# The place weights of a deformable conv kept place first, token second

### Which function is being tuned?

```python
v = (x @ v_w + v_b).reshape(b_, h_, w_, G, C)
deform = (deform + prior) * jax.nn.sigmoid(scale) * MAX_SCALE
weights = (x @ qw_w + qw_b).reshape(b_, h_, w_, G, K)
samp = gather(y0, x0) * (wy0 * wx0)[..., None] + gather(y0, x0 + 1) * (wy0 * wx1)[..., None] \
     + gather(y0 + 1, x0) * (wy1 * wx0)[..., None] + gather(y0 + 1, x0 + 1) * (wy1 * wx1)[..., None]
out = jnp.einsum('bhwgkc,bhwgk->bhwgc', samp, weights)
```

### Which lines change?

The buffer `lane` becomes [x, token]: for each of 32 columns x the weights of 128 tokens in a row. The eviction writes each chunk turned, so that neighbouring x of a token land 128 floats (512 bytes) apart, and neighbouring tokens side by side; its source is read in the order in which it lies in PSUM. It leaves out the padding token at the end of the last chunk (256 elements instead of 288). The look-up reads 128 floats in a row. The buffer becomes 32 floats a partition smaller. Nothing else differs.

```diff
-        lane = part(STEPS * SLOTS * W)
+        lane = part(W * P).rearrange("p (x q) -> p x q", x=W)
...
-        lane3 = lane.rearrange("p (q w) -> p q w", w=W)
...
-                n = SLOTS * W
-                a.activation(lane[:, t0 * n:t1 * n], S1[(u * len(CHUNKS) + c) % 3][:, 0:(t1 - t0) * n], ACT.Copy)\
+                q0, q1 = t0 * SLOTS, min(t1 * SLOTS, P)
+                a.activation(lane[:, :, q0:q1].rearrange("p x q -> p q x"),
+                             S1[(u * len(CHUNKS) + c) % 3][:, 0:(q1 - q0) * W].rearrange("p (q x) -> p q x", x=W),
+                             ACT.Copy)\
                     .then_inc(*ev_s.step(f"c{c}"))
...
-                    ins = pe.matmul(LK[:, (u % 4) * P:(u % 4 + 1) * P], vblk[s][:, x_, :], lane3[:, 0:P, x_],
+                    ins = pe.matmul(LK[:, (u % 4) * P:(u % 4 + 1) * P], vblk[s][:, x_, :], lane[:, x_, :],
                                     start=(x_ == 0), stop=(x_ == W - 1))
```

### What did one profiled run look like?

How to read it: one execution, slowest core, us unless ns; L and a number is a source line. 1 busy time by engine, 2 the same in 40 slices (tenths; PEclk the granted TensorE clock), 3 DMA queues, 4 the chain that set the end, 5 groups by cost and what they waited for, 6 DMA issues and landing times.

```text
span 2469.3 us, 34337 instructions
## 1 busy us (share of the span) xinstructions
PE 2171.3 (88%) x13728; PEld 2026.3 (82%) x13728; DVE 1095.2 (44%) x1791; ACT 1173.2 (48%) x2430; POOL 152.2 (6%) x150
## 2 busy tenths in 40 slices
PE   4999999998999999899999989999967788778666
PEld 2999999988899998889999888999846677677555
DVE  5453343554344355433444533343125555546235
ACT  2554544544455455444545544454333566556232
POOL 1000000000010000001000000100010400101124
PEclk7899999998999999899999989999979799889678
DMA  5700000000000000000000000000041211212130
GB/s 104 214 7 5 12 1 1 1 16 5 5 20 1 1 1 16 5 5 19 1 1 9 1 1 1 7 1 1 10 123 41 72 42 52 60 39 74 41 107 28
DMA packets 129762, 70.98 MB, mean 29 GB/s; under 512 B 53682, under 2 KB 121849, under 8 KB 129604
## 3 DMA queue, kind: packets, MB, share of 16 engines
q1 hardware_dynamic: 124740, 58.86, 9.0%
q0 software_dynamic: 4864, 9.93, 1.2%
HBM read 40.76 MB, written 29.21 MB: 28 GB/s over the span
## 4 chain that ended last, share of the span: by engine, by line
PE 66%; ACT 21%; DVE 4%; issue 4%; POOL 1%; DMA 1%; POOLq 0%; ACTq 0%; DVEq 0%
PE LK L1228 37%; PE S L1216 11%; ACT arena L997 7%; ACT arena L986 5%; ACT arena L978 3%; PE S L1321 3%; PE RT L1405 2%; ACT arena L982 2%; PE S L1378 2%; PE PX L1334 1%; PE S L1397 1%; PE LK L1397 1%; ACT arena L1136 1%; PE OF L1334 1%; PE VX L1366 1%
## 5 line engine op out<-in xcount | busy, mean ns | idle before, releaser
L1228 PE MATMUL LK<-arena 128*128 128x128 f32 x4096 | 916.5, 398 | 26.5 <-ACT arena L997 25.2
L1228 PEld LDWEIGHTS LK<-arena 128*128 128x128 f32 x4096 | 844.0, 217 | 84.2 <-ACT arena L997 36.1
L654 DVE TENSOR_TENSOR arena<-arena 108x2560 f32<-108x2560 f32 (+1 forms) x128 | 386.9, 3023 | 880.6 <-PE S L1216 880.2
L1216 PEld LDWEIGHTS S<-arena 108*128 108x128 f32 x5504 | 639.5, 194 | 14.1 <-DMA b<-in_L_ffn_b 10.2
L1216 PE MATMUL S<-arena 108*128 108x96 f32 x5504 | 640.1, 277 | 11.8 <-DMA b<-in_L_ffn_b 10.0
L1008 ACT ACTIVATE arena<-LK 128x128 f32<-128x128 f32 x64 | 17.8, 278 | 797.2 <-PE LK L1228 797.2
L997 ACT ACTIVATE arena<-S 128x480 f32<-128x480 f32 (+1 forms) x576 | 323.3, 563 | 73.1 <-PE S L1216 73.0
L986 ACT ACTIVATE arena<-arena,small 108x640 f32<-108x640 f32 (+1 forms) x384 | 324.8, 893 | 0.0
L638 DVE TENSOR_TENSOR arena<-small,PX 108x1280 f32<-108x1280 f32 (+1 forms) x128 | 197.0, 1580 | 0.0
L528 POOL DMA_INDIRECT xbuf<-pay,slots x64 | 63.0, 984 | 2059.9 <-DVE pay L738 1716.4
L978 ACT ACTIVATE arena<-arena 108x1280 f32<-108x1280 f32 (+1 forms) x128 | 172.8, 1350 | 11.9 <-DVE arena L638 11.9
(11 more groups left out here) (204 smaller groups left out, 1947.7 us busy)
## 6 DMA issues: line engine op xcount, KB each, us to landing
arena<-vpad SPq DMA_DIRECT2D x320, 40.0 KB
xbuf<-first_row SPq DMA_DIRECT2D x1, 5330.0 KB, 29.8
arena<-xbuf SPq DMA_DIRECT2D x8, 650.0 KB, 8.8
vdr<-arena SPq DMA_DIRECT2D x32, 128.0 KB, 1.7
arena<-vdr SPq DMA_DIRECT2D x32, 128.0 KB, 3.0
xbuf<-first_row SPq DMA_DIRECT2D x1, 2706.0 KB, 25.6
arena<-xbuf SPq DMA_DIRECT2D x8, 330.0 KB, 6.0
ybuf<-arena SPq DMA_DIRECT2D x8, 320.0 KB, 2.5
```

Source lines behind the costliest of these rows:

```text
L654: v.tensor_tensor(left[h][0:ROWS, 0:b - a, :, :], apart[h][0:ROWS, 1, 0:b - a, :].unsqueeze(2).to_broadcast([ROWS, b - a, GS, H]), wm[0:RO ...
L1216: ins = pe.matmul(S1[k % 3][:, (t - t0) * n:(t - t0 + 1) * n], left[h][0:ROWS, t - a, :, :].rearrange("p g y -> p (g y)"), right[h][0:ROWS ...
L1228: ins = pe.matmul(LK[:, (u % 4) * P:(u % 4 + 1) * P], vblk[s][:, x_, :], lane3[:, 0:P, x_], start=(x_ == 0), stop=(x_ == W - 1))
```

### How fast was the old version?

| | |
|---|---|
| median of 3 runs | 2471.07 us (2468.38 to 2472.14) |
| profiled execution, its own time | 2471.13 us |
| its span | 2469.3 us |
| TensorE matmul busy | 2171.3 us, 88% |
| TensorE weight loads (overlap the matmuls) | 2026.3 us, 82% |
| ScalarE busy | 1173.2 us, 48% |
| VectorE busy | 1095.2 us, 44% |
| chain that ended last | PE 66%, ACT 21%, DVE 4%, issue 4% |
| of it, the look-up's matmuls (L1228) | 37% |

### Did it help?

New time over old: 0.919, so faster.

The changed kernel takes 2269.76 us (median of 4 runs, 2269.48 to 2270.64) against 2470.03 us before: a ratio of 0.919, 95% interval 0.917 to 0.921. It is faster by 200 us, less than half of the 432 us that were forecast, and outside the range.

A forecast was written before the change was run, and what follows sets the result against it. The prediction took the conv to end on TensorE, its look-ups bound by stepped reads with ScalarE idling through them: 2471 - 448 + 15 = 2038 us, range 2010 to 2150.

The forecast's parts named there:

- the look-up was bound by the step of its read: First layer's conv, 64 look-ups on TensorE: reading in a row takes 7.3 us instead of 14.30, saving 448 us.
- the clock: TensorE's granted clock, 0.88 in the look-up: a read in a row no longer hides it, adding about 15 us.
- a stepped write hides under ScalarE's own pace: ScalarE's evictions, written 512 bytes apart: 0.86 ns an element if priced like TensorE's read, under ScalarE's 0.94, so no cost.
- the slack of ScalarE: ScalarE waited 73 us for TensorE before 576 evictions, 0.13 us each, so a small rise is absorbed.
- an eviction of twice the time: Middle case for ScalarE's evictions: 0.45 us more each, 0.32 exposed, 184 us in all, giving about 2220 us.
- Its dearest case: Scattered writes over 2.9 ns an element: evictions 0.95 us longer, 0.82 exposed, 472 us, ending about 2495 us; slower given 0.08.

### Why the forecast had the direction right and the size wrong

**The main cause.** The kernel gained 200 us because the look-up's reads in a row are worth about 420 us and the eviction's scattered writes cost 219 of them. With the writes back in a row and the reads in a row the kernel took 2050.5 us; with the scattered writes 2269.8; before the change 2470.7. Of the 219 us, 164 lie between the look-ups, where ScalarE's longer evictions set the pace, and 55 in the look-ups, which ran at a lower clock.

**Right: the look-up was bound by the step of its read.** The forecast compared 0.221 us a record with 0.112 us for expert matmuls of the same size that read in a row, and expected 7.3 us a look-up in place of 14.30. At full clock it took 7.41 us. With writes in a row on both sides the read alone moved 2470.7 to 2050.5 us, 420 us where 433 were forecast net of the clock.

**Wrong, and the step that failed: that a stepped write hides under ScalarE's own pace.** The forecast took the 0.86 ns an element of TensorE's stepped read for ScalarE's stepped write, found it below ScalarE's 0.94 ns, and priced the write at nothing. That carried a rate from one engine's reads to another's writes; none of the rows it used shows a scattered write of ScalarE. It measured 1.7 ns an element (0.78 us until the next operation for 480 elements, 0.40 us for 256). In a row it is (0.45 - 0.29)/192 = 0.83 ns, from evictions of 480 and 288 elements; the second, before the change:

```profile
1009.51 0.46 ACT L997 ACTIVATE arena<-S 128x288 f32<-128x288 f32 x1
1009.80 2.56 ACT L986 ACTIVATE arena<-arena,small 108x736 f32<-108x736 f32 x3
```

The next operation starts 0.33 us later, and an eviction is 973 ns in place of 563. With the stepped read put back and only the writes scattered it still took 973 ns and the kernel 2631.0 us, 160 us above the one before, so it is no collision of the two.

**Wrong too: the slack of ScalarE.** The forecast divided the 73 us that ScalarE had waited for TensorE by 576 evictions and let 0.13 us of each longer one be absorbed. But 57 of the 73 us were waits before the first eviction of each unit, mostly of 0.81 us, for the first matmuls behind the look-up, and they stayed at 57 us in the changed kernel. All waits before evictions fell only from 73.1 to 59.1 us. A unit has eight evictions that cost 0.33 us more and a last, shorter one that costs 0.40 - 0.29 = 0.11 more: 2.75 us, 176 us in 64 units, less 14 absorbed, 162. The time between look-ups grew from 788.4 to 949.4 us, by 161. By the forecast's slack it would have been (0.33 - 0.13) x 576 = 115 us.

**Undersized: the clock.** The forecast gave it 15 us. Look-ups of 7.41 us would make 474 us; they took 555.7, so the clock cost 81 us in them, and 27 us (500.8) where the writes were in a row too. The mean granted clock over the conv was 0.97 before the change and 0.91 after it. A look-up in which the clock began at 0.50 (1.2 GHz) and rose to 1.00 (2.4 GHz) took 9.57 us; one at 1.00 throughout 7.41. By the Trainium skill, "TensorE: Matmul & The Clock Gate", Part 1, the lower clock is the state of an idle array and activity releases it; the trace agrees in that with writes in a row 50 of 64 look-ups took 7.3 to 7.4 us, with a wait of at most 1.1 us right before them, and one took 9.02 us after TensorE had waited 3.12 us for ScalarE. Gaps were not varied alone, so that they lower the clock is argued and not shown: after waits of 1.58 and 1.56 us one look-up took 7.41 us and the next 9.04, and the clock once stood at 0.50 through 4.0 us in which TensorE was busy for 3.90. The first matmuls were 41.8 us busier too, but they run in the stretches that ScalarE paces, and the sum comes out without them. The kernel before did not show the clock's price, because the stepped read took 14.2 to 14.4 us a look-up at either clock.

**The sum as it came out.** 2470 us, less 442 for look-ups of 7.41 us, plus 81 for the clock in them, plus 161 for the evictions between them, is 2270 us, and 2269.8 were measured.

**The range.** The text itself priced an eviction of twice the time at about 2220 us, and the range ended at 2150. The case that came was of that kind: 0.33 us more in place of 0.45, but nearly all of it exposed, and with the clock's share 2270 us. With no row for the price of a scattered write, the range should have held it. Its dearest case, an eviction 0.95 us longer, adds up to 2038 + 472 = 2510 us and not to 2495, which leaves out its own 15 us for the clock.

**Where the price begins.** With steps of 2, 4 and 32 floats in the eviction's writes, evictions took 593, 1007 and 979 ns and the kernel 2063, 2291 and 2271 us. The Trainium skill, "SBUF — State Buffer", Specifications (TRN2), says that this memory has lines of 16 bytes and wants at least two hits in a line for full bandwidth; the runs agree with it for ScalarE's writes: two floats in 16 bytes cost 34 ns over a row's 559, one float costs over 400.

### What carries over to other kernels?

When a buffer is turned between two engines, look for the side that can take the step without paying. Here the eviction's destination was the dear side; with the token innermost, so that the step lies in its read of PSUM and up to 15 floats are written side by side, the same buffer cost 15 ns an eviction in place of 414, and the kernel took 2055.5 us in place of 2269.8. Price a step only from rows of the same engine, direction and memory. Before you count an engine's waits as slack, look where they lie: a wait for work that itself comes late, as the 0.81 us at the start of each unit here, absorbs nothing. And where a change makes TensorE wait more, allow for a lower clock in the dense matmuls behind: here 55 us on top of 164.

### What was not expected of the hardware?

- ScalarE's write with a step of 512 bytes takes 1.7 ns an element against 0.83 in a row, and from 16 bytes on the distance hardly matters: 1007 ns an eviction at 16 bytes, 979 at 128, 973 at 512.
- ScalarE's read of PSUM with a step of 128 bytes is almost free: 574 ns an eviction against 559.
- A matmul bound by a stepped read hides the clock: all look-ups together were busy 918.3 us with a mean clock of 0.89 over the span, and 916.5 us with 0.92; read in a row they were busy 555.7 us with 0.89 and 500.8 us with 0.93.
